# A Mamba and expert block on one core: the octet jobs of B transposes, states and state products one slot later, x activated ahead of the octet's silus

## The chip, the cores and the metric

The kernel runs on one core of a Trainium2 chip. The core has five engines with instruction streams of their own: TensorE (PE in the profile, PEld for its weight loads), VectorE (DVE), ScalarE (ACT), GpSimd (POOL) and SyncE (SP, which issues the DMAs). They meet only at semaphores: an instruction waits until a counter has reached a value, and everything behind it on its engine waits with it. The metric is the device time of one execution in microseconds, lower is better.

## The reference

The input is 16 sequences of 256 tokens with 256 channels. Layer one normalises the input and puts it through a Mamba-2 block (32 heads of 8 channels, state 64, chunks of 128 tokens), adds the normalised result to the input; layer two is a choice of two feed-forward experts for each token, in the same frame. What matters here is the Mamba block:

```
proj = u @ W_in.T                           # x (256), B (2048), C (2048) channels, z, A
xBC  = silu(conv_b + sum(xp[:, w:w+L] * conv_w[:, w] for w in range(4)))   # 4 taps along time
x, B, C = split(xBC)
L        = exp(segsum(A))                   # within a chunk of 128 tokens
Y_diag   = einsum('bclhn,bcshn,bhcls,bcshp->bclhp', C, B, L, X)
states   = einsum('bclhn,bhcl,bclhp->bchpn', B, decay_states, X)
Y_off    = einsum('bclhn,bchpn,bhcl->bclhp', C, states_before, exp(A_cumsum))
out      = rmsnorm((Y_diag + Y_off + D*X) * silu(z)) @ W_out.T
```

With two chunks in a sequence only the first chunk hands a state on, and only the second gets a product of C and state.

## The kernel before

Sequences are worked on in eight pairs (512 tokens); the code of one pair is a body. All engines run the same loop over 32 slots, and each engine's code says what it does in slot n. A slot projects one tile of 128 channels (B tiles in even slots, C tiles in odd ones; slots 0 and 1 project a tile of x as well): `project` on TensorE (line 928, six matmuls of 512 columns in two groups of three, one group for each half of the input channels), then `newest_tap` on ScalarE (line 1188), then three `taps` on VectorE (line 1610). There are two banks p_proj, so the projection of a tile waits for the last tap of the tile two before it. The very first projection of a body waits instead, for each half of the input, for the count of VectorE's finished takes (line 936); the last job that VectorE takes in a body before are the two halves of the normalised, transposed input (XH0+ and XH1+, `take_norm`, line 1562).

Eight tiles (4 of B and 4 of C) make an octet of eight heads. When the last tap of eight tiles is done, ScalarE puts them through the silu in two slots (n % 8 = 1 and 2, `silu_pairs`, line 1211). Then, for each octet q, come five jobs in five slots that follow each other (`octet_of`, line 49, and `slot_jobs`, line 54): two of B transposes (BT, `b_transposes`), one of states (ST, `chunk_states`), one that transposes the states (SX), and one that multiplies C by the states (YO, `y_from_state`). The job itself is TensorE's, in slot n; what comes out is taken out of its bank in slot n + 1: by ScalarE for BT (into b_tok) and ST (into st_x), by VectorE for SX (into states, `take_states`, line 1601) and YO (into y_off, `take_y_off`, line 1627). GpSimd adds y_off to xd (`add_off`, line 1430). The last octet of a body (q = 3) has its jobs in slots 2 to 6 of the next body, with a "-" in their names.

All such jobs share three banks p_t in turn, in the order of one list for a body (`JOBS`); a job waits until the job three before it in the list has been taken. `take`, `wait_taken` and `taken_before` count places in this list.

Beside this, head g = n - 11 is mixed in slot n: scores for two heads on TensorE (odd slots, line 980), VectorE's `mix` with the decay (line 1622), and for every four heads a quad of matmuls into p_y (slots n % 4 = 0, ahead of the projection, line 995). Decays are made by GpSimd (`decay_exponents`, lines 1386 and 1390) and exponentiated by ScalarE (line 1242); there are eight buffers for them, so GpSimd waits for the quad that frees one.

x itself (two tiles) is activated by ScalarE in slot 9 (`silu_x`, line 1219) and transposed early on TensorE in slot 10 (XD), for the states.

Of the kernel before, what the change touches and what calls it, by code (L numbers as in the profile page):

```python
# [12 lines left out]
P = 128  # L13
BATCH, SEQ, DM = 16, 256, 256
HEADS, NSTATE, HDIM, TAPS = 32, 64, 8, 4
PAIRS = BATCH // 2
# [6 lines left out]
QUADS, QH, QT = 4, 8, 8  # L23
SLOTS = 2 * NT
# [29 lines left out]
def slot_jobs(n, first):  # L54
    jobs = ["XH0+", "XH1+"] if n == SLOTS - 1 else [f"ZA{c}" for c in za_blocks(n)]
    q, v, tag = octet_of(n)
    if not (tag and first):
        if v in (0, 1):
            jobs.append(f"BT{q}{v}{tag}")
        if v in (2, 3):  # L60
            jobs.append(f"{'ST' if v == 2 else 'SX'}{q}{tag}")
    if n == NEXT:
        jobs.append("XD")
    if n in X_TOKENS:
        jobs.append(f"XT{X_TOKENS.index(n)}")
    if v == 4 and not (tag and first):
        jobs.append(f"YO{q}{tag}")
    if n == 13 and not first:
        jobs.append("YH1-")
    if n == 29:  # L70
        jobs.append("YH0")
    if n in (4, 5):
        jobs.append("CST" if n == 4 else "CSK")
    if not first and n in OUT_JOBS:
        jobs.append(OUT_JOBS[n])
    return jobs


NEXT = LAG - 1
X_TOKENS = (14, 30)  # L80
OUT_JOBS = {15: "YT0-", 17: "OP0-", 18: "YT1-", 20: "OP1-"}
JOBS = {first: sum((slot_jobs(n, first) for n in range(SLOTS)), []) for first in (True, False)}
# [492 lines left out]
def mamba_block(nc, w_hi, w_lo, u_in, xh_hi, xh_lo, w_up, w_down, u, w_tiles, w_za, z_bias, conv_w, conv_b, d_skip, rms_w, w_out, mats, pick, marks, cs_dram, x1_dram, b_up, b_down, w_gate, out):  # L575


    with ExitStack() as ctx:
# [182 lines left out]
        def octet(n, i):  # L761

            if not 0 <= n < SLOTS:
                return None, None, None, None
            q, v, tag = octet_of(n)
            if i == 0 and tag or i == PAIRS and not tag:
                return None, None, None, None
            return (i - 1 if tag else i), q, v, tag

        def tile_of(n):  # L770

            return n % (2 * QT)
# [136 lines left out]
        def _(pe):  # L909
# [179 lines left out]
            def heads_and_octets(n, i):  # L1089

                now = heads_at(n, i)
                if now and now[0] < PAIRS and now[1] % 2 == 0:
                    scores(*now)
                if i < PAIRS:
                    for c in za_blocks(n)[1:]:
                        project_za(i, c)
                ii, q, v, tag = octet(n, i)
                if v in (0, 1):
                    b_transposes(ii, q, v, i, tag)
                if v == 2:  # L1100
                    chunk_states(ii, q, i, tag)
                if v == 3:
                    state_transposes(ii, q, i, tag)
                if n == NEXT and i < PAIRS:
                    early_transposes(i)
                if n in X_TOKENS:
                    x_transposes(i, X_TOKENS.index(n))
                if v == 4:
                    y_from_state(ii, q, i, tag)
# [77 lines left out]
        def _(act):  # L1187
# [58 lines left out]
            def copy_out(dst, t):  # L1246
                nc.scalar.activation(dst, t, ACT.Copy).then_inc(s_tdone["act"], 1)  # L1247
# [39 lines left out]

            def take_octet(n, i):

                ii, q, v, tag = octet(n - 1, i)  # L1290
                if v in (0, 1):
                    copy_out(b_tok[:, v], take(f"BT{q}{v}{tag}", i)[:])
                if v == 2:
                    copy_out(st_x[:], take(f"ST{q}{tag}", i)[:, 0:2 * P])

            def squares(i):
                wait_taken(act, "YH1-", i + 1)
# [5 lines left out]
            def one_pass(i):  # L1303
                first = i == 0
                for n in range(SLOTS):
                    for head in last_heads(n, i) + (early_heads(n, i) if n % QH == 0 else []):
                        decays(*head)
                    if n == 3:
                        softplus(i)
                    take_octet(n, i)  # L1310
                    if n == NEXT + 1:
                        take_early_x(i)
                    if n - 1 in X_TOKENS:
                        take_x(i, X_TOKENS.index(n - 1))
                    if n == 6:
                        take_cs_beyond(i)
                    if n in (12, 24):
                        take_off(i, n // HALF)
                    if n < XT:
                        newest_tap(i, 2 * n)  # L1320
                    newest_tap(i, seq(n), n)
                    for head in early_heads(n, i) if n % QH else []:
                        decays(*head)
                    if n % QT in (1, 2):
                        q, h = (n // QT - 1) % QUADS, n % QT - 1
                        if n > QT or not first:
                            silu_pairs(i if n > QT else i - 1, q, h)
                        if n == QT + 1:
                            silu_x(i)
                        if n == 2 * QT + 2:  # L1330
                            silu_z(i)
                    if not first and n == 2 * QT:
                        squares(i - 1)
# [34 lines left out]
        def _(pool):  # L1368
# [60 lines left out]

            def add_off(n, i):  # L1430

                ii, q, v, tag = octet(n - 1, i)
                if v == 4:
                    wait_taken(pool, f"YO{q}{tag}", i)
                    if q % 2 == 0:
                        pool.wait_ge(s_xd, ii * 2 + q // 2 + 1)
                    else:
                        pool.wait_ge(s_xadd, ii * 4 + q)
                    later = xd[:, q // 2].rearrange("p (b c l) -> p b c l", b=2, c=2)[:, :, 1]
                    pool.tensor_tensor(later, later, y_off[:].rearrange("p (b l) -> p b l", b=2), ALU.add).then_inc(s_xadd, 1)  # L1440
# [17 lines left out]
            def one_pass(i):  # L1458
                first = i == 0
                for n in range(SLOTS):  # L1460
                    exponents_at(n, i)
                    if n == NEXT + 1:
                        x_decayed(i)
                    if n in (12, 13):
                        x_skipped(i, n - 12)
                    add_off(n, i)
                    if not first:
                        if n == 23:
                            pow_of(rstd2[:], ve2[:], s_ln2pow, s_ln2, i * 9, i)
                        if n in (24, 25):  # L1470
                            norm_out(i - 1, n - 24)
                        if n == 26:
                            add_residual(i - 1)
                    if n == 27:
                        pow_of(rstd[:], ve[:], s_lnpow, s_ln, i * 13 + 22, i)
                    if n in (28, 29):
                        norm_apply(i + 1, i, (0, 1) if n == 28 else (2, 3))
# [17 lines left out]
        def _(dve):  # L1495
# [180 lines left out]

            def take_octet(n, i):

                ii, q, v, tag = octet(n - 1, i)
                if v == 3:  # L1680
                    take_states(ii, q, i, tag)
                if v == 4:
                    take_y_off(ii, q, i, tag)

            def takes(n, i):
                for c in za_blocks(n - 1):
# [158 lines left out]
```

## Time and profile before

| | |
|---|---|
| time before, median of 3 runs | 1263.66 us (1261.48 to 1264.63) |
| profiled execution: its time, and its span | 1262.04 us, 1260.2 us |
| mean granted TensorE clock | 0.976 of full |
| PE busy | 1071.9 us, 85% |
| DVE busy | 1020.0 us, 81% |
| ACT busy | 784.0 us, 62% |
| POOL busy | 743.0 us, 59% |
| chain that ended last | PE 29%, ACT 23%, POOL 20%, DVE 14%, issue 10% |

The span is the time from the first to the last instruction; the execution's own time is a little longer. A busy share is a mean over the Mamba stage (eight bodies, to about 1000 us) and the experts after it. The chain of work that ended last is followed back from the end, at each step to what released the waiting instruction; here it passes through all four computing engines.

### The profile page before, as it was taken

Reading aid. Unit: us, or ns where it says so; the run is one execution under the profiler, and the core shown is the slowest. Engines: PE = TensorE matmul, PEld = TensorE weight load, DVE = VectorE, ACT = ScalarE, POOL = GpSimd, SP = SyncE. Lnnn points to the kernel's source line nnn. Section 1 sums busy time; section 2 is a strip of 40 time slices with the busy share of each in tenths; the row PEclk is TensorE's granted clock in tenths of the full one; section 3 lists DMA queues with packets and bytes.
Section 4 is the critical chain, followed back from the end, with each engine's and each line's share of the span. In section 5 each row is a group of like instructions: output and inputs, shape, how many; then the busy total and the mean of one; then the engine's idle time right before and its main releaser. Section 6 shows DMA issues by size and latency. Waiting matters only on the chain.

```text
span 1260.2 us, 24759 instructions
## 1 busy us (share of the span) xinstructions
PE 1071.9 (85%) x9264; PEld 841.8 (67%) x9264; DVE 1020.0 (81%) x1889; ACT 784.0 (62%) x1166; POOL 743.0 (59%) x800
## 2 busy tenths in 40 slices
PE   3798889888888888888888888888888789999996
PEld 3566666666666666666666666666666568899995
DVE  7888889888988898789878988889888754776564
ACT  3576676666666666667667666666676662554452
POOL 1167446754685559455936593659365826667765
PEclk9899999999999999899999999999999888999998
DMA  5222123222321332123212221223222431113111
GB/s 206 78 85 68 68 87 109 68 68 95 117 68 54 104 108 80 55 95 102 85 51 96 100 84 62 101 85 104 72 86 70 137 91 35 50 51 89 62 35 50
DMA packets 53415, 104.29 MB, mean 83 GB/s; under 512 B 4656, under 2 KB 35760, under 8 KB 52784
## 3 DMA queue, kind: packets, MB, share of 16 engines
q1 hardware_dynamic: 53296, 102.71, 24.4%
q8 instruction: 74, 1.21, 0.4%
q14 instruction: 45, 0.37, 0.1%
HBM read 93.78 MB, written 8.91 MB: 81 GB/s over the span
## 4 chain that ended last, share of the span: by engine, by line
PE 29%; ACT 23%; POOL 20%; DVE 14%; issue 10%; DMA 2%; POOLq 0%; SPq 0%; ACTq 0%; DVEq 0%
PE p_proj L913 7%; POOL decay L1386 7%; ACT bc L1217 6%; PE p_proj L269 6%; DVE bc L1619 6%; ACT bc L1208 5%; POOL decay L1390 4%; PE p_g L269 3%; POOL u_norm L1446 3%; PE p_g L990 3%; ACT L1217 2%; ACT L1244 2%; PE p_t L269 2%; POOL u_norm L1455 2%; ACT b_tok L1247 2%
## 5 line engine op out<-in xcount | busy, mean ns | idle before, releaser
L1619 DVE SCALAR_TENSOR_TENSOR bc<-p_proj,cw,bc 128x510 f32<-128x510 f32 (+2 forms) x768 | 561.0, 740 | 120.4 <-ACT bc L1208 113.8
L1386 POOL TENSOR_TENSOR decay<-cs_rows,cs_tok 128x512 f32<-128x512 f32 x256 | 269.7, 1054 | 208.8 <-PE p_y L1006 165.0
L1208 ACT ACTIVATE bc<-p_proj,cb,cw 128x512 f32<-128x512 f32 x256 | 197.5, 771 | 157.9 <-PE p_proj L913 157.9
L913 PE MATMUL p_proj<-xh_hi,w_hi 128*128 128x512 f32 x544 | 244.0, 449 | 59.2 <-DVE bc L1619 42.5
L1244 ACT ACTIVATE decay<-decay 128x512 f32<-128x512 f32 x256 | 158.8, 627 | 146.5 <-POOL decay L1390 144.9
L913 PE MATMUL p_proj<-xh_hi,w_lo 128*128 128x512 f32 x544 | 217.6, 400 | 0.0
L913 PE MATMUL p_proj<-xh_lo,w_hi 128*128 128x512 f32 x544 | 217.4, 400 | 0.0
L1390 POOL TENSOR_SCALAR_AFFINE_SELECT decay<-decay 128x512 f32<-128x512 f32 x256 | 164.5, 642 | 59.6 <-POOL decay L1386 59.6
L1625 DVE TENSOR_TENSOR decay<-p_g,decay 128x512 f32<-128x512 f32 x256 | 174.2, 681 | 12.9 <-PE p_g L990 12.8
L913 PEld LDWEIGHTS p_proj<-xh_hi,w_hi 128*128 128x128 f32 x544 | 103.7, 191 | 121.0 <-DVE bc L1619 69.7
L990 PEld LDWEIGHTS p_g<-bc 64*128 64x128 f32 x2048 | 128.4, 191 | 79.1 <-issue 78.8
L990 PE MATMUL p_g<-bc 64*128 64x128 f32 x2048 | 152.0, 288 | 32.7 <-DVE decay L1625 32.4
L1217 ACT ACTIVATE bc<-bc 128x1024 f32<-128x1024 f32 x128 | 127.9, 1049 | 0.4
L913 PEld LDWEIGHTS p_proj<-xh_hi,w_lo 128*128 128x128 f32 x544 | 104.3, 192 | 24.9
L913 PEld LDWEIGHTS p_proj<-xh_lo,w_hi 128*128 128x128 f32 x544 | 104.7, 193 | 12.4
L1440 POOL TENSOR_TENSOR xd<-xd,y_off 128x256 f32<-128x256 f32 x32 | 23.5, 734 | 94.4 <-DVE y_off L1634 94.4
L477 DVE TENSOR_TENSOR w_lo<-xT,w_hi 128x512 fp32r<-128x512 f32 x64 | 48.8, 762 | 34.0 <-ACT w_hi L363 33.8
L1006 PE MATMUL p_y<-decay,x_pad 128*32 128x128 f32 x2048 | 69.4, 276 | 0.0
L1027 PE MATMUL p_t<-mats_sb,bc 128*128 128x128 f32 x256 | 43.3, 294 | 23.7 <-ACT bc L1217 23.7
L358 ACT ACTIVATE xT<-p_proj,bu 128x512 f32<-128x512 f32 x64 | 44.1, 688 | 31.0 <-PE p_proj L269 28.4
L1006 PEld LDWEIGHTS p_y<-decay,x_pad 128*32 128x32 f32 x2048 | 52.2, 110 | 10.0 <-issue 6.7
L1027 PEld LDWEIGHTS p_t<-mats_sb,bc 128*128 128x128 f32 x256 | 28.4, 146 | 40.6 <-issue 21.2
(168 smaller groups left out, 2042.1 us busy)
## 6 DMA issues: line engine op xcount, KB each, us to landing
cs_rows<-sums SPq DMA_DIRECT2D x128, 512.0 KB, 3.7
bc<-w_tiles SPq DMA_DIRECT2D x4, 1088.0 KB, 8.5
x_in<-u SPq DMA_DIRECT2D x8, 512.0 KB, 5.2
z_raw<-u SPq DMA_DIRECT2D x8, 512.0 KB, 4.0
x_dram<-u_norm SPq DMA_DIRECT2D x8, 512.0 KB, 3.3
x_in<-x_dram SPq DMA_DIRECT2D x8, 512.0 KB, 4.3
bc<-x_dram SPq DMA_DIRECT2D x8, 512.0 KB, 4.9
out<-bc SPq DMA_DIRECT2D x7, 512.0 KB, 3.2
```

Of the source, the lines that this page charges most:

```text
L269: r = nc.tensor.matmul(out_, x, y, start=(first and m == 0), stop=(last and m == 2))
L913: r = nc.tensor.matmul(out, x, y, start=(k == 0 and m == 0), stop=(last and m == 2))
L990: r = nc.tensor.matmul(p_g[e][:, c * P:(c + 1) * P], bc[rows, tb, c * P:(c + 1) * P], bc[rows, tb + 1, c * P:(c + 1) * P], start=True, sto ...
L1006: r = nc.tensor.matmul(p_y[32 * k:32 * (k + 1), c * P:(c + 1) * P], x_pad[:, at:at + 32], decay[:, (QUAD * t + k) % NL, c * P:(c + 1) * P] ...
L1027: r = nc.tensor.transpose(t[:, (2 * j + b) * P:(2 * j + b + 1) * P], bc[:, tb, 2 * b * P:(2 * b + 1) * P], ident)
L1208: nc.scalar.activation(dst, p_proj[m % 2][:], ACT.Identity, bias=cb[:, m:m + 1], scale=cw[:, m, TAPS - 1:TAPS]).then_inc(s_tap3, 1)
L1217: nc.scalar.activation(v, v, ACT.Silu).then_inc(s_silu, 1)
L1244: nc.scalar.activation(decay[:, g % NL], decay[:, g % NL], ACT.Exp).then_inc(s_exp, 1)
L1386: pool.tensor_tensor(v, row, cs_tok[:, i % 2, :, g].unsqueeze(2).broadcast_to([P, NBC, P]), ALU.subtract).then_inc(s_sub, 1)
L1390: pool.affine_select(out=v, in_=v, compare_op=ALU.is_ge, fill=-1e30, base=0, pattern=[[0, NBC], [1, P]], channel_multiplier=-1).then_inc(s ...
L1619: nc.vector.scalar_tensor_tensor(out=d3[:, :, shift:], in0=src[:, :, :SEQ - shift], scalar=cw[:, m, w:w + 1], in1=d3[:, :, shift:], op0=AL ...
L1625: nc.vector.tensor_tensor(decay[:, g % NL], p_g[g % 2][:], decay[:, g % NL], ALU.mult).then_inc(s_m, 1)
```

## The change

The jobs of an octet stand one slot later on TensorE, and so do their takes on ScalarE and VectorE and GpSimd's add: `NEXT` is 11 and not 10. YO2 so comes to stand in slot 31, and what takes it stands in slot 0 of the next body (`octet_behind`). The early transposes of x stay in slot 10 under a name of their own, `XD_SLOT`. ScalarE's `silu_x` stands ahead of the two silus of slot 9 and not behind them, and its second `take_off` (the e_off of the body's second half) in slot 25 and not 24.

```diff
-    if n == NEXT:
+    if n == XD_SLOT:
         jobs.append("XD")
...
-NEXT = LAG - 1
+NEXT = LAG
+XD_SLOT = LAG - 1
...
+        def octet_behind(n, i):
+
+            body = i if n else i - 1
+            ii, q, v, tag = octet(n - 1 if n else SLOTS - 1, body) if body >= 0 else (None,) * 4
+            return body, ii, q, v, tag
...
-                if n == NEXT and i < PAIRS:
+                if n == XD_SLOT and i < PAIRS:
                     early_transposes(i)
...
             def take_octet(n, i):

-                ii, q, v, tag = octet(n - 1, i)
+                body, ii, q, v, tag = octet_behind(n, i)
                 if v in (0, 1):
-                    copy_out(b_tok[:, v], take(f"BT{q}{v}{tag}", i)[:])
+                    copy_out(b_tok[:, v], take(f"BT{q}{v}{tag}", body)[:])
...
-                    if n == NEXT + 1:
+                    if n == XD_SLOT + 1:
                         take_early_x(i)
...
-                    if n in (12, 24):
+                    if n in (12, 25):
                         take_off(i, n // HALF)
...
+                    if n == QT + 1:
+                        silu_x(i)
                     if n % QT in (1, 2):
                         q, h = (n // QT - 1) % QUADS, n % QT - 1
                         if n > QT or not first:
                             silu_pairs(i if n > QT else i - 1, q, h)
-                        if n == QT + 1:
-                            silu_x(i)
...
             def take_octet(n, i):

-                ii, q, v, tag = octet(n - 1, i)
+                body, ii, q, v, tag = octet_behind(n, i)
                 if v == 3:
-                    take_states(ii, q, i, tag)
+                    take_states(ii, q, body, tag)
                 if v == 4:
-                    take_y_off(ii, q, i, tag)
+                    take_y_off(ii, q, body, tag)
```

`take_octet` stands once for ScalarE and once for VectorE; GpSimd's `add_off` and `x_decayed` change in the same way. The wait of a body's first projection (line 936 before) is not touched.

The order of the instructions shows what this moves. First VectorE where one body ends and the next begins, before; L1634 is the take of YO2, L1558 and L1560 the two halves of the normalised input, L1619 the taps, L1625 the mix:

```order
L1634 TENSOR_TENSOR y_off<-p_t,e_off 128x256
L1619 SCALAR_TENSOR_TENSOR bc<-p_proj,cw,bc 128x2x253
L1558 CAST xh_hi<-p_t 128x512
L1560 TENSOR_TENSOR xh_lo<-p_t,xh_hi 128x512
L1558 CAST xh_hi<-p_t 128x512
L1560 TENSOR_TENSOR xh_lo<-p_t,xh_hi 128x512
L1619 SCALAR_TENSOR_TENSOR bc<-p_proj,cw,bc 128x2x255
L1625 TENSOR_TENSOR decay<-p_g,decay 128x512
L1619 SCALAR_TENSOR_TENSOR bc<-p_proj,cw,bc 128x2x254
L1619 SCALAR_TENSOR_TENSOR bc<-p_proj,cw,bc 128x2x253
L1625 TENSOR_TENSOR decay<-p_g,decay 128x512
L1619 SCALAR_TENSOR_TENSOR xT<-p_proj,cw,xT 128x2x255
```

And the same place after (all lines of the code behind line 780 are 7 higher there):

```order
L1626 SCALAR_TENSOR_TENSOR bc<-p_proj,cw,bc 128x2x253
L1565 CAST xh_hi<-p_t 128x512
L1567 TENSOR_TENSOR xh_lo<-p_t,xh_hi 128x512
L1565 CAST xh_hi<-p_t 128x512
L1567 TENSOR_TENSOR xh_lo<-p_t,xh_hi 128x512
L1626 SCALAR_TENSOR_TENSOR bc<-p_proj,cw,bc 128x2x255
L1632 TENSOR_TENSOR decay<-p_g,decay 128x512
L1626 SCALAR_TENSOR_TENSOR bc<-p_proj,cw,bc 128x2x254
L1626 SCALAR_TENSOR_TENSOR bc<-p_proj,cw,bc 128x2x253
L1632 TENSOR_TENSOR decay<-p_g,decay 128x512
L1641 TENSOR_TENSOR y_off<-p_t,e_off 128x256
L1626 SCALAR_TENSOR_TENSOR xT<-p_proj,cw,xT 128x2x255
```

The take of YO2 has moved from ahead of the normalised input to behind it, past three taps of tile 33 and two mixes.

TensorE around slots 6 to 8, where octet 3 of the body before ends: L1052 is SX, L1064 is YO, L990 the scores, L1006 the quad into p_y. Before:

```order
L1064 MATMUL p_t<-bc,states 64x128 x8
L913 MATMUL p_proj<-xh_hi,w_hi 128x512
L913 MATMUL p_proj<-xh_lo,w_hi 128x512
L913 MATMUL p_proj<-xh_hi,w_lo 128x512
L913 MATMUL p_proj<-xh_hi,w_hi 128x512
L913 MATMUL p_proj<-xh_lo,w_hi 128x512
L913 MATMUL p_proj<-xh_hi,w_lo 128x512
L990 MATMUL p_g<-bc 128x128 x8
L1006 MATMUL p_y<-decay,x_pad 32x128 x16
```

After:

```order
L1059 MATMUL p_t<-mats_sb,st_x 128x128 x2
L920 MATMUL p_proj<-xh_hi,w_hi 128x512
L920 MATMUL p_proj<-xh_lo,w_hi 128x512
L920 MATMUL p_proj<-xh_hi,w_lo 128x512
L920 MATMUL p_proj<-xh_hi,w_hi 128x512
L920 MATMUL p_proj<-xh_lo,w_hi 128x512
L920 MATMUL p_proj<-xh_hi,w_lo 128x512
L997 MATMUL p_g<-bc 128x128 x8
L1071 MATMUL p_t<-bc,states 64x128 x8
L1013 MATMUL p_y<-decay,x_pad 32x128 x16
```

YO has moved from ahead of the projection of slot 7 to between that slot's scores and the quad of slot 8.

ScalarE in slots 2 to 5 (L1217 the silu, L1236 and L1239 the softplus, L1208 the newest tap, L1244 decays, L1247 copies out of a bank). Before:

```order
L1239 ACT_TABLE_LOAD
L1239 ACTIVATE a_abs<-a_abs 128x128
L1247 ACTIVATE b_tok<-p_t 128x512
L1208 ACTIVATE bc<-p_proj,cb,cw 128x512
L1244 ACT_TABLE_LOAD
L1244 ACTIVATE decay<-decay 128x512
L1247 ACTIVATE b_tok<-p_t 128x512
L1208 ACTIVATE bc<-p_proj,cb,cw 128x512
L1244 ACTIVATE decay<-decay 128x512
L1247 ACTIVATE st_x<-p_t 128x256
```

After:

```order
L1246 ACT_TABLE_LOAD
L1246 ACTIVATE a_abs<-a_abs 128x128
L1215 ACTIVATE bc<-p_proj,cb,cw 128x512
L1251 ACT_TABLE_LOAD
L1251 ACTIVATE decay<-decay 128x512
L1254 ACTIVATE b_tok<-p_t 128x512
L1215 ACTIVATE bc<-p_proj,cb,cw 128x512
L1251 ACTIVATE decay<-decay 128x512
L1254 ACTIVATE b_tok<-p_t 128x512
L1215 ACTIVATE bc<-p_proj,cb,cw 128x512
```

The first b_tok copy has left the place between softplus and the tap of slot 3, and each copy after it stands ahead of the next slot's tap.

## Rows read from the trace of the kernel before

**Rows 1.** The waits between 133.75 and 998.4 us, seven bodies: total, times, longest.

```profile
POOL decay L1386 <- PE p_y L1006: 148.5, 29, 12.7
...
DVE bc L1619 <- ACT bc L1208: 99.7, 104, 3.5
...
PE p_proj L913 <- DVE bc L1619: 34.4, 69, 1.4
...
PE p_t L1043 <- ACT b_tok L1247: 24.7, 21, 3.0
...
PE p_t L1027 <- ACT bc L1217: 18.8, 27, 0.9
```

**Rows 2.** Stretches from one body's first projection to the next.

```profile
core 0: us, PE busy (x) PEld busy (x) DVE busy (x) ACT busy (x) POOL busy (x), PEclk, DMA share, GB/s
133.75:257.77 124.02, 107.48 (x986) 80.81 (x982) 107.47 (x191) 82.53 (x123) 74.21 (x85) 0.97 0.24 80
...
380.36:502.88 122.52, 104.69 (x986) 78.88 (x982) 107.34 (x191) 82.94 (x124) 74.76 (x86) 1.00 0.26 85
502.88:628.03 125.15, 107.48 (x987) 80.63 (x983) 107.39 (x192) 83.04 (x124) 74.78 (x86) 0.97 0.25 84
628.03:752.58 124.55, 106.28 (x987) 79.90 (x983) 107.82 (x191) 82.92 (x124) 74.77 (x86) 0.99 0.24 84
```

**Rows 3.** Timeline at one body start, 752.58: start us, length us, engine, line, operation.

```profile
753.38 0.40 PE L913 MATMUL p_proj<-xh_hi,w_hi 128*128 128x512 f32 x1
...
753.84 0.39 PE L913 MATMUL p_proj<-xh_hi,w_lo 128*128 128x512 f32 x1
...
754.86 0.68 DVE L1625 TENSOR_TENSOR decay<-p_g,decay 128x512 f32<-128x512 f32 x1
...
755.59 0.76 ACT L1208 ACTIVATE xT<-p_proj,cb,cw 128x512 f32<-128x512 f32 x1
...
756.39 2.31 DVE L1619 SCALAR_TENSOR_TENSOR xT<-p_proj,cw,xT 128x510 f32<-128x510 f32 x3 [0.85 <-ACT xT L1208]
...
758.75 0.50 PE L913 MATMUL p_proj<-xh_hi,w_hi 128*128 128x512 f32 x1 [1.31 <-DVE xT L1619]
```

**Rows 4.** Groups by line and shape: busy us, mean ns, idle before.

```profile
L1440 POOL TENSOR_TENSOR xd<-xd,y_off 128x256 f32<-128x256 f32 x32 | 23.5, 734 | 94.4 <-DVE y_off L1634 94.4
...
L1607 DVE COPY states<-p_t 64x64 f32<-64x64 f32 x64 | 13.9, 217 | 0.4
...
L1634 DVE TENSOR_TENSOR y_off<-p_t,e_off 128x256 f32<-128x256 f32 x32 | 13.3, 415 | 1.3 <-PE p_t L1064 1.3
...
L1247 ACT ACTIVATE st_x<-p_t 128x256 f32<-128x256 f32 x32 | 12.0, 375 | 0.2
```

**Rows 5.** The timeline in slots 3 and 4 of that body.

```profile
773.28 0.58 ACT L1247 ACTIVATE b_tok<-p_t 128x512 f32<-128x512 f32 x1
773.76 0.77 ACT L1208 ACTIVATE bc<-p_proj,cb,cw 128x512 f32<-128x512 f32 x1
...
774.57 0.75 DVE L1619 SCALAR_TENSOR_TENSOR bc<-p_proj,cw,bc 128x510 f32<-128x510 f32 x1 [3.51 <-ACT bc L1208]
...
777.10 0.64 PE L1043 MATMUL p_t<-b_tok,x_dec 128*32 128x128 f32 x16 [2.98 <-ACT b_tok L1247]
```

**Rows 6.** The timeline in slots 6 to 9 of that body.

```profile
783.62 1.09 PE L1064 MATMUL p_t<-bc,states 128*64 128x128 f32 x16
...
786.23 1.16 PE L990 MATMUL p_g<-bc 64*128 64x128 f32 x16
787.32 1.08 PE L1006 MATMUL p_y<-decay,x_pad 128*32 128x128 f32 x32
...
791.89 0.75 DVE L1619 SCALAR_TENSOR_TENSOR bc<-p_proj,cw,bc 128x510 f32<-128x510 f32 x1 [1.10 <-ACT bc L1208]
```

**Rows 7.** The timeline in slot 30 of that body.

```profile
867.22 0.63 ACT L1244 ACTIVATE decay<-decay 128x512 f32<-128x512 f32 x1 [2.45 <-POOL decay L1390]
867.75 0.76 ACT L1208 ACTIVATE bc<-p_proj,cb,cw 128x512 f32<-128x512 f32 x1
...
868.78 1.39 DVE L1619 SCALAR_TENSOR_TENSOR bc<-p_proj,cw,bc 128x506 f32<-128x506 f32 x2
```

More of the change, by code:

```diff
@@ L1288, in take_octet @@
             def take_octet(n, i):
-                ii, q, v, tag = octet(n - 1, i)
+                body, ii, q, v, tag = octet_behind(n, i)
                 if v in (0, 1):
-                    copy_out(b_tok[:, v], take(f"BT{q}{v}{tag}", i)[:])
+                    copy_out(b_tok[:, v], take(f"BT{q}{v}{tag}", body)[:])
                 if v == 2:
-                    copy_out(st_x[:], take(f"ST{q}{tag}", i)[:, 0:2 * P])
+                    copy_out(st_x[:], take(f"ST{q}{tag}", body)[:, 0:2 * P])
             def squares(i):
@@ L1430, in add_off @@
             def add_off(n, i):
-                ii, q, v, tag = octet(n - 1, i)
+                body, ii, q, v, tag = octet_behind(n, i)
                 if v == 4:
-                    wait_taken(pool, f"YO{q}{tag}", i)
+                    wait_taken(pool, f"YO{q}{tag}", body)
                     if q % 2 == 0:
@@ L1461, in one_pass @@
                     exponents_at(n, i)
-                    if n == NEXT + 1:
+                    if n == XD_SLOT + 1:
                         x_decayed(i)
@@ L1677, in take_octet @@
             def take_octet(n, i):
-                ii, q, v, tag = octet(n - 1, i)
+                body, ii, q, v, tag = octet_behind(n, i)
                 if v == 3:
-                    take_states(ii, q, i, tag)
+                    take_states(ii, q, body, tag)
                 if v == 4:
-                    take_y_off(ii, q, i, tag)
+                    take_y_off(ii, q, body, tag)
             def takes(n, i):
```

## Prediction

> **What bounds the kernel now.** I read the busy shares first (the table above), then the waits of seven bodies, then the bodies one by one, then the timeline where an octet meets a projection. The busy shares show no full engine. The waits show a ring [rows 1]: VectorE waits for ScalarE's newest tap (99.7 us in seven bodies, 14.2 a body), TensorE waits for VectorE's last tap before the next projection (34.4), GpSimd for the p_y quads that free decay buffers (148.5). Of the octets' own waits on TensorE, at which the change aims, the two large ones are 18.8 (B transposes for the silu) and 24.7 (states for the b_tok copy), 43.5 in all or 6.2 a body. The bodies [rows 2] last 122.52 us where TensorE has its full clock, with VectorE busy 107.34 (88%) and TensorE 104.69 (85%). So VectorE is the fullest engine, its work doesn't change, and what TensorE stops waiting for is gained only where VectorE was idle because of it.
>
> **The body's first projection: a wait that the change adds.** project(i, 0) waits for a count of VectorE's finished takes: all of the bodies before, less one, for its first three matmuls, and all for its second three. Before, the last two takes of a body are the two halves of the next body's normalised input, which is what is meant. After, YO2 is the last job of slot 31, its take stands in slot 0 of the next body, and the count is the same; so the second three matmuls now wait for the y_off multiplication of YO2. On VectorE that stands behind the last tap of tile 33 and a mix (the rows of the change show both). The price from the timeline of one body start [rows 3]: the second three start at 753.38 and the last of them ends at 753.84 + 0.39 = 754.23. The mix ends at 754.86 + 0.68 = 755.54, y_off takes 0.415 [rows 4], so they would start at about 755.96, 2.58 later. ScalarE covers part of this: it took that tile only at 755.59, having waited for GpSimd's decays, 1.36 after the end. What is left is 2.58 - 1.36 = 1.22, and VectorE, which already waited 0.85 for that tap and did its three taps in a row after it, starts them 1.22 later; y_off itself (0.42) lies in that wait. Behind the waiting matmul stand on TensorE ZA0, the next two projections and all else; the projection at 758.75 waited 1.31 for those very taps, so it moves by what they move. From there to the softplus everything hangs on the same ring, and no idle stretch of VectorE takes it up: the next large one, 3.51 [rows 5], is itself ScalarE's chain that starts from these projections. Seven body starts: 7 x 1.22 = +8.5. Bounds: 0 if GpSimd's decays come still later than they do, 7 x 2.58 = 18 if ScalarE is no longer late.
>
> **The octets: the waits go, the gain is handed back at the quads.** The worst is slot 4 [rows 5]: TensorE idles 2.98 for the second b_tok copy, because ScalarE does softplus with its tables, a b_tok copy (773.28), the tap (773.76), a table, a decay and the next copy. After, the first copy leaves slot 3, so the tap comes 0.48 earlier (773.76 - 773.28), and VectorE, which idled 3.51 for it, too. The states matmul stands a slot later, so TensorE reaches the next projections early. But YO3 moves from slot 6 to slot 7, between the scores and the p_y quad of slot 8 [rows 6]. Before: YO3 783.62, scores 786.23, quad 787.32. After, VectorE's mix of slot 6, which the scores need, is 0.48 earlier by the tap and 0.43 by the two state copies (2 x 0.217 [rows 4]) that have left slot 6, so the scores stand at about 785.3. The mix has then just ended; VectorE does its middle tap (0.74, a row of [rows 5] for one of the same kind) and the state copies, until 786.4 to 786.5; YO3's matmuls need these and take 1.09, and the quad starts at about 787.5, no earlier than now. GpSimd's exponents, which wait for it, ScalarE's decay and VectorE's next tap (1.10 idle) hang on the quad: gain nothing. The same order stands before the quads of slots 16 and 24, where scores, products and quad now follow one another; I take nothing there either. The 0.58 of each b_tok copy [rows 5] only changes its slot on ScalarE. Silu_x ahead of the two silus is nothing: the same three activations stand ahead of the next tap, and its 1.04 delays only silus that are needed a slot later than before.
>
> One place loses. GpSimd's add for YO1 (0.734; it had idled 94.4 in all ahead of 32 of these [rows 4]) moves behind the exponents of slot 24 and there delays the residual chain, which GpSimd works off without a pause; ScalarE waits 2.45 for it in slot 30 [rows 7]. There the st_x copy (0.375 [rows 4], about 0.28 net of overlap) now also stands between that decay and the tap. The tap ends at 867.75 + 0.76 = 868.51 before, so 1.0 later at 869.5; VectorE got to it at about 868.78 + 0.70 = 869.48 (the second of two taps), and without the state copies (now in slot 31) at 869.0. So it loses 0.5 in each of the seven bodies that have a residual: +3.5. Bounds: -0.48 at each of four octets of eight bodies (-15.4) if the lead outlives the quads; -50 (eight times 6.2) would need VectorE busy 107.3 of 116.3, 92%, and I give it almost nothing; above, +1 a body (+8).
>
> **TensorE's clock.** The bodies of 124.02, 125.15 and 124.55 [rows 2] are those in which it fell to half after the 2.98 us idle of slot 4 (the granted clock of these bodies is 0.97, 0.97 and 0.99 of full, 1.2 GHz for a few microseconds and 2.4 else; 1.00 in the body of 122.52): together 1.50 + 2.63 + 2.03 = 6.2 over 122.52. After, that idle is cut in two, the transposes of BT31 and then the cumsums: I take all 6.2 off. But between the two halves of the first projection there is now an idle of up to 2.58 in each of seven bodies. That can cost between nothing and the same three falls; I take half, +3. Net -3.2.
> [...]
>
> **Sum.** Against the profiled execution, 1262.0 (span 1260.2 and 1.8 around it): +8.5 + 3.5 - 3.2 = +8.8, so 1270.8. The median of the runs is 1.6 above the profiled one, so 1272.5, 0.7% slower. A measurement of this kernel can tell about 0.3% (3.8 us) from no change.
>
> **Rivals.**
> First, faster: the lead outlives the quads. For it: the lead at slot 4 is real, and 43.5 us of waits go. Against: the exponents are made only after a quad, and GpSimd (148.5 in all) and VectorE (1.10 at slot 9) wait there now. Decided by whether the quads of slots 8, 16 and 24 come earlier within the body; from 0.3 us a quad on it wins over the first projection. Time: -15.4 + 8.5 - 6.2 + 3 = -10, 1253.5. Chance 0.18.
> Second, no change: ScalarE's tap of x at the body start is late anyway. For it: it came to that tile 1.36 after TensorE had it ready, held by decays that GpSimd makes, and GpSimd becomes later, not earlier. Then the first projection costs about 0.5 a body: 3.5 + 3.5 - 3.2 = +4, and with a small lead left about 0: 1264. Chance 0.18.
> Third, the clock: the new idle halves it in all seven bodies. 7 x 2.05 (the mean of the three excesses) = 14.4 in place of 3: +20, 1284. For it three falls of seven behind 2.98; against it four that did not fall, and the new one is shorter. Chance 0.1.
> That the change does not move what it says is excluded by the order of the instructions.
> The forecast itself: 0.54.
>
> **Numbers.** 1272.5 is the likeliest; its own range 1266 to 1280. With the rivals the range is 1252 to 1285, which leaves out about one in ten on each side. Slower by over 0.3%: the forecast's 0.54 less a little, and the third rival, 0.63. Within: 0.18. Faster: 0.19.
>
> **What would show it.** Right: a new wait of TensorE's p_proj for VectorE's y_off of about 2.5 us, seven times; VectorE's first tap of xT about 1.2 later than it would be; B transposes and states nearly without waits on TensorE, and in their place more waits of p_proj for VectorE's taps; GpSimd's wait for p_y as long as before; VectorE's idle for ScalarE at 14 a body or more; all seven bodies near 124 us. Wrong: no wait at the first projection, or ScalarE's tap of x still waiting for GpSimd and not for TensorE; quads of slots 8 and 16 that come earlier against the body's start; bodies under 122 us.

## The result and the profile after

The changed kernel takes 1284.38 us (median; 1282.68 to 1286.91) against 1264.14 for the kernel before (now of four runs): 1.0163 times as long, with a 95% interval of 1.0136 to 1.0191. The forecast was 1272.5; the sign is right and the loss is 20 us and not 8.8. The profiled execution took 1282.68 with a span of 1280.9, that is 20.7 more than the span before, and its mean granted clock is 0.974 against 0.976. Lines of the code behind line 780 stand 7 lower in the changed kernel (L913 is now L920, L1006 is L1013, L1634 is L1641). Where falls of TensorE's clock are counted below, they are those of the one profiled execution of a kernel, and other executions of the same kernel differ in them: that of before ran from 1258.16 us at a mean granted clock of 0.981 to 1269.71 us at 0.970.

The waits in the seven bodies from 134.04 us on, in the changed kernel (engine, operation and line <- what it waited for: us in total, times, longest), to be laid beside [rows 1]:

```profile
POOL decay L1393 <- PE p_y L1013: 240.1, 36, 14.5
...
ACT bc L1215 <- PE p_proj L920: 111.2, 91, 3.0
DVE bc L1626 <- ACT bc L1215: 108.8, 101, 3.0
...
PE p_g L997 <- DVE decay L1632: 52.2, 64, 1.7
PE p_proj L920 <- DVE bc L1626: 46.6, 77, 1.4
...
PE p_proj L920 <- DVE y_off L1641: 16.5, 7, 2.4
PE p_t L961 <- DVE sp L1598: 15.7, 7, 2.2
...
PE p_t L1071 <- DVE states L1614: 7.6, 7, 1.2
```

The two waits at which the change aims, of TensorE for the silu and for the b_tok copies (43.5 in [rows 1]), are gone. Four others stand in their place: the first projection for y_off, seven times, 16.5; the cumulative sums of slot 4 for VectorE's softplus, seven times, 15.7; more waiting for VectorE's taps (46.6 for 34.4); and, the largest, the scores for VectorE's mix (52.2 for 24.3). The last stood so before:

```profile
PE p_g L990 <- DVE decay L1625: 24.3, 28, 1.5
```

VectorE waits 108.8 for ScalarE where it waited 99.7.

The bodies one by one (window in us, length, busy us and instruction count of each engine, granted clock, DMA share, GB/s), to be laid beside [rows 2]:

```profile
core 0: us, PE busy (x) PEld busy (x) DVE busy (x) ACT busy (x) POOL busy (x), PEclk, DMA share, GB/s
134.04:260.16 126.12, 105.47 (x986) 80.34 (x983) 107.92 (x191) 82.77 (x122) 74.37 (x85) 0.99 0.25 79
260.16:386.15 125.99, 105.50 (x987) 80.33 (x983) 107.94 (x191) 83.41 (x123) 74.64 (x86) 0.99 0.25 83
386.15:513.12 126.97, 105.72 (x986) 80.17 (x983) 107.94 (x191) 83.39 (x123) 74.63 (x86) 0.99 0.25 82
513.12:640.97 127.85, 107.08 (x986) 81.42 (x983) 108.11 (x191) 83.40 (x123) 74.63 (x86) 0.97 0.26 82
```

No body keeps the full clock (2.4 GHz) throughout, and none is under 125.9, where the body at full clock before was 122.52. The records place the falls to half (1.2 GHz): at the first projection's wait, or up to 1.6 us behind its end, in five of seven bodies, and behind the wait for the softplus (slots 4 and 5) in four; nine in all. Before there were four: in slot 4 of three bodies, twice as long in that of 125.15 as in the others, and a second one 102.5 us into the body of 124.02.

The start of the body of 386.15, one of the two in which the clock held there (start us, length us, engine, line, operation, idle before), to be laid beside [rows 3]:

```profile
386.15 0.50 PE L920 MATMUL p_proj<-xh_hi,w_hi 128*128 128x512 f32 x1
...
386.97 1.52 DVE L1626 SCALAR_TENSOR_TENSOR bc<-p_proj,cw,bc 128x508 f32<-128x508 f32 x2
...
388.41 0.68 DVE L1632 TENSOR_TENSOR decay<-p_g,decay 128x512 f32<-128x512 f32 x1
389.00 0.41 DVE L1641 TENSOR_TENSOR y_off<-p_t,e_off 128x256 f32<-128x256 f32 x1
...
389.47 0.50 PE L920 MATMUL p_proj<-xh_hi,w_hi 128*128 128x512 f32 x1 [2.36 <-DVE y_off L1641]
...
390.56 0.78 ACT L1215 ACTIVATE xT<-p_proj,cb,cw 128x512 f32<-128x512 f32 x1 [1.58 <-PE p_proj L920]
...
391.37 2.31 DVE L1626 SCALAR_TENSOR_TENSOR xT<-p_proj,cw,xT 128x510 f32<-128x510 f32 x3 [1.95 <-ACT xT L1215]
...
411.80 1.89 PE L961 MATMUL p_t<-mats_sb,sp 128*32 128x128 f32 x8 [2.25 <-DVE sp L1598]
...
413.62 0.80 PE L920 MATMUL p_proj<-xh_hi,w_hi 128*128 128x512 f32 x1
```

The second three matmuls of the projection wait 2.36 for y_off; ScalarE's first tile of x waits 1.58 for that matmul and no longer for GpSimd; VectorE's three taps wait 1.95 where they waited 0.85. The last two rows are slot 4 of the same body: an idle of 2.25 before the cumulative sums, and behind it a projection matmul of 0.80 where one at full clock takes 0.40 to 0.50.

### The profile page after: what moved, and what is told of

Its sections match the earlier page's. It is cut to its first block, busy times and chain, and to the rows that moved or that the text cites. A ratio compares the mean times of both kernels' runs of the same rounds, so it can differ in the third digit from the quotient of the medians.

```text
span 1280.9 us, 24759 instructions
## 1 busy us (share of the span) xinstructions
PE 1070.1 (84%) x9264; PEld 846.8 (66%) x9264; DVE 1025.1 (80%) x1889; ACT 787.2 (61%) x1166; POOL 744.0 (58%) x800
## 4 chain that ended last, share of the span: by engine, by line
PE 39%; DVE 19%; ACT 18%; issue 11%; POOL 10%; DMA 2%; POOLq 0%; ACTq 0%; SPq 0%; DVEq 0%
PE p_proj L920 11%; DVE bc L1626 8%; ACT bc L1215 6%; PE p_proj L270 6%; PE p_g L997 5%; ACT bc L1224 4%; POOL decay L1393 4%; PE p_y L1013 4%; DVE decay L1632 4%; PE p_g L270 3%; POOL decay L1397 2%; ACT L1224 2%; PE p_t L270 2%; PE p_t L1071 2%; PE p_t L920 2%
## 5 line engine op out<-in xcount | busy, mean ns | idle before, releaser
L1393 POOL TENSOR_TENSOR decay<-cs_rows,cs_tok 128x512 f32<-128x512 f32 x256 | 269.0, 1051 | 300.8 <-PE p_y L1013 257.9
L920 PE MATMUL p_proj<-xh_hi,w_hi 128*128 128x512 f32 x544 | 244.3, 449 | 87.6 <-DVE bc L1626 59.7
L920 PE MATMUL p_proj<-xh_hi,w_lo 128*128 128x512 f32 x544 | 219.0, 403 | 0.0
L920 PE MATMUL p_proj<-xh_lo,w_hi 128*128 128x512 f32 x544 | 218.8, 402 | 0.0
L920 PEld LDWEIGHTS p_proj<-xh_hi,w_hi 128*128 128x128 f32 x544 | 105.1, 193 | 154.4 <-DVE bc L1626 95.6
L920 PEld LDWEIGHTS p_proj<-xh_hi,w_lo 128*128 128x128 f32 x544 | 105.0, 193 | 24.9
L920 PEld LDWEIGHTS p_proj<-xh_lo,w_hi 128*128 128x128 f32 x544 | 105.8, 194 | 12.5
L1013 PE MATMUL p_y<-decay,x_pad 128*32 128x128 f32 x2048 | 70.0, 278 | 0.0
L1013 PEld LDWEIGHTS p_y<-decay,x_pad 128*32 128x32 f32 x2048 | 52.7, 111 | 11.5 <-issue 9.8
L270 PE MATMUL p_proj<-xh_hi,w_hi 128*128 128x512 f32 x128 | 54.0, 422 | 1.2 <-ACT xT L359 1.2
L1409 POOL TENSOR_TENSOR rstd<-ve,mhalf 128x4 f32<-128x4 f32 x17 | 17.6, 1035 | 57.8 <-DVE ve L1682 54.4
L270 PE MATMUL p_proj<-xh_lo,w_hi 128*128 128x512 f32 x128 | 51.0, 398 | 0.0
```

Source lines behind the costliest of these rows:

```text
L270: r = nc.tensor.matmul(out_, x, y, start=(first and m == 0), stop=(last and m == 2))
L920: r = nc.tensor.matmul(out, x, y, start=(k == 0 and m == 0), stop=(last and m == 2))
L1013: r = nc.tensor.matmul(p_y[32 * k:32 * (k + 1), c * P:(c + 1) * P], x_pad[:, at:at + 32], decay[:, (QUAD * t + k) % NL, c * P:(c + 1) * P] ...
L1393: pool.tensor_tensor(v, row, cs_tok[:, i % 2, :, g].unsqueeze(2).broadcast_to([P, NBC, P]), ALU.subtract).then_inc(s_sub, 1)
```

## The experiments

Theory A: the loss is the first projection's wait, plus the clock falls behind two idle times, plus the quads of slots 8, 16 and 24, ahead of which an octet's products now stand. Its rivals are told with each run. All ratios are against the kernel before.

**One part undone: the first projection waits for its own two takes.**

```
-                    if m == 0:
+                    if m == 0 and i == 0:
                         pe.wait_ge(s_tdone["dve"], taken_before("dve", i) + k + 1 - KT)
+                    if m == 0 and i != 0:
+                        wait_taken(pe, f"XH{k}+", i - 1)
```

> The changed kernel, but the first projection of a body waits for the two takes that it reads (XH0+ and XH1+) and no longer for a count that ends with the octet's y_off. Theory A (the wait at the body's start is a loss of its own): in the changed kernel the bodies that keep full clock there start their first projection 1.41 us later within the body, and five of seven also lose about 1.05 us because the granted clock halves behind that wait; so 7 x 1.41 + 5 x 1.05 = 15 us less, about 1269 us, with the projection's wait for VectorE near the 1.1 us of before and no half-clock window at a body's start. Rival B (the loss is set by the later octets at the quads of products, and the wait only moves it forward): what is won at the start is waited for again at the first quad of slot 8; no more than 3 us less, 1281 to 1285 us.

Measured: 1263.37 us, ratio 0.9997 (0.9979 to 1.0014). The whole loss goes, 21 us. Of its bodies, those at full clock last 123.1 (the third, at 123.68, is longer by about 0.6, as it is in the runs with filled idle times below; why stays open):

```profile
259.96:383.06 123.10, 104.15 (x986) 79.31 (x983) 107.82 (x191) 83.28 (x123) 74.63 (x86) 1.00 0.25 85
383.06:506.74 123.68, 104.19 (x986) 79.35 (x982) 107.78 (x191) 83.28 (x123) 74.62 (x86) 1.00 0.25 85
506.74:629.83 123.09, 104.17 (x987) 79.34 (x983) 107.83 (x191) 83.29 (x123) 74.64 (x86) 1.00 0.26 85
629.83:754.59 124.76, 105.67 (x986) 80.47 (x982) 108.00 (x191) 83.27 (x123) 74.64 (x86) 0.99 0.25 84
```

No half-clock window stands at a body's start any more. Rival B falls: what is won at the start is not waited for again. It is 6 us more than Theory A expected, for two reasons: the wait is worth 1.7 a body against this kernel (below), and only two bodies still fall in slot 5, where four fell in slots 4 and 5, although the idle before the cumulative sums is the same (15.7 in seven bodies, 2.2 the longest).

**One part alone: only octet 2's products with the state one slot later.**

```
-    if v == 4 and not (tag and first):
+    if v == 4 and q != 2 and not (tag and first):
         jobs.append(f"YO{q}{tag}")
+    if n == SLOTS - 1:
+        jobs.append("YO2")
```

(and the same on TensorE, VectorE and GpSimd)

> The kernel before, with one part of the change alone: the products with the state of octet 2 (YO2) are issued one slot later on TensorE, and taken on VectorE at the start of the next body, so that the first projection's count ends with that take. All other octets stay. Theory A: the new wait alone makes most of the changed kernel's loss: 7 x 1.41 = 10 us for the wait, 5 us for a clock that falls behind it, less up to 6 us if the falls of slot 4 go: 1273 to 1279 us. Rival B (the loss belongs to the octets' later takes in the slots after): no more than 3 us over the kernel before, 1264 to 1267 us.

Measured: 1282.28, ratio 1.0143 (1.0120 to 1.0165): 18 us of the change's 20 come from this one move, a little more than Theory A's upper end. Bodies without a fall at the start run 1.44 behind the kernel before from slot 1 on. And the clock falls eleven times: at four body starts, and in slots 4 and 5 of all seven bodies, where the kernel before, with the same 2.98 us idle, fell in three:

```profile
260.38:387.03 126.65, 106.89 (x987) 80.93 (x983) 107.59 (x191) 83.17 (x124) 74.80 (x85) 0.97 0.25 83
387.03:512.70 125.67, 105.98 (x987) 79.85 (x983) 107.46 (x191) 83.04 (x124) 74.81 (x85) 0.99 0.25 83
```

**The same move, with the projection's own waits.** The two edits above together, on the kernel before.

> The kernel before with octet 2's products with the state one slot later (as in the run that cost 18 us), but with the first projection waiting for its own two takes (XH0+, XH1+) alone. Theory A (all of those 18 us are the count's wait, 7 x 1.44 = 10, and the clock that falls in more bodies behind it, 8): the kernel before again, 1261 to 1267 us, with two or three half-clock windows in the bodies instead of eleven. Rival B (the later take of YO2 itself makes VectorE late for the tiles that follow): the projection's wait goes, but VectorE's first tiles stay late by the 0.9 us that the take lasts, so 6 us over before or more, 1270 to 1274 us.

Measured: 1265.33, ratio 1.0014 (0.9997 to 1.0031), no change. The later take itself costs nothing that the noise lets one see; the count's wait and what hangs on it cost the 18. The second half of Theory A's text missed: not two or three half-clock windows (falls to half) are left in the bodies but seven, six of them behind the idle of slot 4, and none at a body's start. So how often the clock falls behind one and the same idle is not a constant of that idle.

**The quads of products ahead of the octet's products with the state.**

```
                 if v == 4:
+                    ahead = quad_at(n + 1, i) if n + 1 < SLOTS else quad_at(0, i + 1)
+                    if ahead:
+                        mix_quad(*ahead)
+                        quads_done.add(ahead)
                     y_from_state(ii, q, i, tag)
...
-                    if quad:
+                    if quad and quad not in quads_done:
                         mix_quad(*quad)
```

> The changed kernel, but on TensorE the quad of products (p_y) that stood right behind an octet's products with the state stands ahead of them, as it stood ahead of them in time in the kernel before. Theory A (the quads of slots 8, 16 and 24 come 0.54, 0.38 and 0.57 us later because the products with the state, and their wait for VectorE's take of the states, stand in front of them): 7 x 1.49 = 10 us less, about 1274 us, and GpSimd's wait for p_y falls from 257.9 us toward the 165.0 of before. Rival B (the quads are late for their own inputs, so their order on TensorE counts for nothing): 1281 to 1287 us, GpSimd's wait for p_y unchanged within 15 us.

Measured: 1273.28, ratio 1.0077 (1.0052 to 1.0102), the 11 us of Theory A. Its other sign missed: GpSimd's wait for p_y went from 257.9 to 239.5 only. The reason stands in the rows of GpSimd's own waits. In the kernel before it also waited 94.4 for y_off ahead of its adds [rows 4], which stood ahead of the exponents in its queue; 165.0 and 94.4 are 259.4. After, that second wait is 0.6, and the whole of it is booked at the exponents:

```profile
POOL decay L1393 <- PE p_y L1013: 257.9, 41, 14.5
```

So this total says nothing of the quads. (In the seven bodies alone it is 148.5 and 89.8 before, and 240.1 after.)

**Both edits together.**

> Both edits together on the changed kernel: the first projection waits for its own two takes, and the quads of products stand ahead of the octets' products with the state. Apart, the first took 21 us off and the second 11. Theory A (two losses in different places of the body, each of its own): they add, 1284 - 21 - 11 = 1252 us, 0.9% below the kernel before. Rival B (one loss seen twice: the pipeline can't run ahead of what sets the body's length): 1261 to 1264 us, no gain over the first edit alone.

Measured: 1242.96, ratio 0.9829 (0.9813 to 0.9845): 1.7% faster than the kernel before, and 9 us better than the sum of the two. Rival B falls. Two things account for most of the 9. The first is the clock: with the quads moved alone, it fell 14 times in the bodies (at all seven starts, five times in slot 5, twice in slots 24 and 25), against nine in the changed kernel and two with the first edit alone; together it falls five times, where seven would be left if the changes added: two falls, up to 3 us. So the 11 us of the quads alone were a net of more, and their closeness to Theory A's 10 was in part luck. The second is the body itself, here at full clock:

```profile
255.16:375.43 120.27, 103.86 (x985) 79.28 (x983) 108.02 (x191) 83.87 (x123) 74.72 (x86) 1.00 0.26 87
```

Without the first projection's wait the quads' order takes 2.8 off a body (123.10 to 120.27). With the wait it takes 2.1 off, judged by bodies with one fall each, at the start (125.99 to 123.88 in the body at 510.11 of the run with the quads alone). Seven times 0.7 is 5 us. Half of it is a lead at the body's start that the wait hides: slot 1 begins at 5.55 with both edits and at 5.90 with the first alone, but no earlier than in the changed kernel (8.66) with the quads alone.

The timeline of slot 7 and 8 in a body that starts at 497.53:

```profile
530.07 1.16 PE L999 MATMUL p_g<-bc 64*128 64x128 f32 x16 [0.79 <-DVE decay L1640]
531.16 1.08 PE L1015 MATMUL p_y<-decay,x_pad 128*32 128x128 f32 x32
532.18 1.09 PE L1073 MATMUL p_t<-bc,states 128*64 128x128 f32 x16
```

and with the first edit alone, in the body that starts at 506.74:

```profile
539.60 1.16 PE L999 MATMUL p_g<-bc 64*128 64x128 f32 x16 [0.81 <-DVE decay L1634]
540.70 1.09 PE L1073 MATMUL p_t<-bc,states 128*64 128x128 f32 x16
541.72 1.08 PE L1015 MATMUL p_y<-decay,x_pad 128*32 128x128 f32 x32
```

Counted from the body's start, the quad stands at 33.63 in the first and at 34.98 in the second; in the kernel before it stood at 34.74 (787.32 - 752.58, [rows 6]). The scores are early in both: 32.54 and 32.86, against 33.65 before. The octet's move does give a lead of 0.8 to 1.1, and the products, when they stand ahead of the quad, take all of it.

The start of the first projection of a slot, in us from the start of the body, in bodies where the clock does not fall (of the changed kernel there is none; its row is a body with one fall at its start):

| | slot 8 | slot 16 | slot 24 | slot 31 | next body |
|---|---|---|---|---|---|
| before (752.58) | 35.75 | 64.29 | 93.00 | 117.00 | 122.80 |
| changed (260.16) | 38.89 | 67.77 | 97.08 | 120.00 | 125.99 |
| own takes (506.74) | 35.99 | 64.87 | 94.18 | 117.10 | 123.08 |
| own takes, quads ahead (255.16) | 35.67 | 63.65 | 90.94 | 114.28 | 120.27 |

**The idle at the body's start filled with work.** The first three matmuls of the first projection are run three times over, and then for good; the repeats' results are overwritten.

```
+                    for _ in range(3 if m == 0 and k == 0 and i != 0 else 0):
+                        split3(p_proj[m % 2][:], w_hi[:, k, cols], w_lo[:, k, cols], xh_hi[:, k], xh_lo[:, k], k, True)
                     r = split3(p_proj[m % 2][:], w_hi[:, k, cols], w_lo[:, k, cols], xh_hi[:, k], xh_lo[:, k], k, k == KT - 1)
```

> The changed kernel with work added: the first three matmuls of the first projection of a body (those that read XH0+) run three times over before they run for good, which fills TensorE for about 2 us while it waits for VectorE's y_off; the repeats' results are overwritten. Theory A (the idle time is what lets the clock fall there): the half-clock windows at body starts go, the wait itself stays, and the time drops by about 5 x 1.05 = 5 us to 1279; if windows at slot 5 follow in their place, 1.5 us each come back. Rival B (the clock falls there for the work that came before, whatever stands in the gap): as many windows at body starts, and 1284 us or some us more.

Measured: 1279.63, ratio 1.0127 (1.0106 to 1.0147), 4.7 us less than the changed kernel. TensorE's wait for y_off shrinks to what the repeats don't fill, and every half-clock window at a body's start goes; but now six of seven bodies have one in slots 4 and 5, behind an idle that is as long as ever:

```profile
PE p_t L963 <- DVE sp L1600: 15.7, 7, 2.2
...
PE p_proj L920 <- DVE y_off L1643: 2.2, 7, 0.3
```

**Both idle times filled.** As above, and the B transposes ahead of the cumulative sums repeated three times as well.

```
-                for j in range(2):
+                for j in [0, 1] * (4 if q == 3 and h == 1 else 1):
```

> The changed kernel with both of its long idle times of TensorE filled with repeated work: the first three matmuls of the first projection (three times over) and the four B transposes that stand ahead of the cumulative sums in slot 4 (three times over); the repeats' results are overwritten. With the first alone filled, the five half-clock windows at body starts went and six of seven bodies had one at slot 5. Theory A (idle time lets the clock fall): no half-clock window between 130 and 1000 us, and 9 x 1.2 = 11 us less than the changed kernel, 1273 us; less if the added transposes reach beyond the 2.25 us that they fill. Rival B (a fall comes once in a body, wherever the work leaves room): windows appear in other slots, and the time stays at 1279 to 1284 us.

Measured: 1272.95, ratio 1.0067 (1.0051 to 1.0084), 11 us less than the changed kernel for work added. Between 130 and 1000 us no half-clock window is left. Rival B falls. The bodies with both idle times filled, and, behind them, two of the run with the first alone (the body without and one with the fall in slot 5):

```profile
135.02:259.82 124.80, 107.52 (x1007) 82.16 (x1004) 107.86 (x191) 82.81 (x122) 74.39 (x85) 1.00 0.24 80
259.82:384.63 124.81, 107.59 (x1008) 82.15 (x1004) 107.85 (x191) 83.42 (x123) 74.65 (x86) 1.00 0.25 84
```

```profile
136.45:261.25 124.80, 106.30 (x996) 80.94 (x992) 107.80 (x191) 82.76 (x122) 74.39 (x85) 1.00 0.24 80
261.25:387.58 126.33, 107.74 (x995) 81.93 (x991) 107.91 (x191) 83.40 (x123) 74.64 (x86) 0.99 0.24 83
```

These bodies price the parts apart. At full clock the changed kernel's body is 124.8, with the first projection's wait in it; without that wait it is 123.1: 1.7. A fall at the start makes 126.0 of 124.8: 1.2. A fall in slot 5 makes 126.33 of 124.80: 1.5.

**Both edits, and slot 4's idle filled.**

> The two edits of the run beside it (own takes, quads ahead) and the four B transposes ahead of the cumulative sums run three times over, which fills the last long idle time of TensorE in a body. Theory A (idle time lets the clock fall): what half-clock windows the two edits leave at slot 5 go, about 1.5 us each; with two to six of them left 3 to 9 us below the run beside it, 1243 to 1250 us. Rival B: windows stay or move, no difference beyond 2 us.

Measured: 1238.88, ratio 0.9800 (0.9783 to 0.9817), the fastest of all, 4 us below the run without the fill. The windows of slots 4 and 5 go; but slots 24 and 25, where one stood, now have three (95.5 us into the body, in three of seven; one there costs about 0.6, 120.83 for 120.28), so that the gain stays under half of the upper figure of Theory A, and Rival B has a part in it.

**One part alone: x activated ahead of the pair of tiles.** On the kernel before.

```
+                    if n == QT + 1:
+                        silu_x(i)
                     if n % QT in (1, 2):
...
-                        if n == QT + 1:
-                            silu_x(i)
```

> The kernel before, with one part of the change alone: ScalarE activates xT ahead of the pair of tiles, and no longer behind it, at the head of its group of slot 5. Theory A: ScalarE's order inside one group is all that changes, and its readers are not late: within 2 us of the kernel before, 1262 to 1266 us. Rival B (the pair of tiles is what the next scores wait for, and the activation of xT now stands ahead of it): 0.6 us in each of eight bodies, 5 us more, 1268 to 1270 us.

Measured: 1262.06, ratio 0.9985 (0.9970 to 1.0000). No difference beyond the noise; Rival B falls.

## Why the prediction was right in sign and short in size

The difference of the two spans is 20.7. By the runs above it is made of these terms, beside those of the prediction:

| term | predicted | measured | from |
|---|---|---|---|
| the first projection's wait | 7 x 1.22 = +8.5 | 7 x 1.7 = +12 | 124.8 against 123.1 |
| octets, quads, slot 30 | +3.5 | 7 x 0.57 = +4 | 123.1 against 122.52 [rows 2] |
| clock: falls of before | -6.2 | -6.2 | [rows 2] |
| clock: falls of after | +3 | 5 x 1.2 + 4 x 1.5 = +12 | the filled runs |
| sum | +8.8 | +22 | 20.7 in the spans |

**The step that failed is the clock's.** "I take all 6.2 off" rested on that idle being cut in two. It was cut, from 2.98 to 2.25, and that is not enough: slots 4 and 5 cost 6 again. And for the new idle of 2.36 the text took half of three falls; it let the clock fall at five of seven starts. Nor were the three excesses behind its 2.05 the price of three like falls: of the four that the records of before show, one lasted twice as long, and one stood 102.5 us into its body, far from slot 4. With both idle times filled by useless work the falls go and 11 us come back, so the idle times are the cause. A net -3.2 was in truth about +6, which is 9 of the 12 us that the sum fell short. The third rival (1284, given one chance in ten) had nearly the right time for half the right reason: it placed all of the clock's loss at the body starts, 14.4 at the price of 2.05 each, where it is 6 there, at 1.2, and 6 more in slots 4 and 5.

**The first projection's wait** was right in place, number and chain: seven waits for y_off, 2.36 where 2.58 was worked out, ScalarE's tap held by TensorE and not by GpSimd, VectorE's taps later. Its price was sized at 1.22, as if ScalarE's tap began with the end of the last matmul; it begins 0.12 behind it (390.56 against 390.04 + 0.40). The rows show VectorE 1.10 more idle at that tap (1.95 for 0.85), the projections 1.41 later than before in bodies without a fall there, and the body 1.7 longer than with the wait taken away. The 0.3 between the last two is a small lead at the body's start that the change gives and the wait hides (slot 1 begins at 5.90 with the own takes, at 6.18 before). Moving YO2 alone, with and without the wait (+18 and +1), shows that nothing else in the change matters as much.

**The octets' lead is handed back at the quads** is confirmed nearly to the number. The text put the scores of slot 8 at 785.3, that is 32.7 into the body, and the quad at 787.5, that is 34.9; with the wait taken away they stand at 32.86 and 34.98. It also named what does it, YO3's 1.09 between scores and quad, and the run with the quads ahead shows that this is so: slots 8, 16 and 24 start 0.3, 1.2 and 3.2 earlier. The text did not go on to ask what the other order would give. Its first rival, in which the lead outlives the quads, has the mechanism of that kernel, though not its time (1253.5, with the wait left in).

**Slot 30** was mis-placed. The loss of 0.5 a body there is not seen: from slot 24 to slot 31 the kernel with its own takes wins back 1.1 of the 1.2 that it is behind by slot 24. What then makes the body 0.3 to 0.6 longer is mostly slot 31 itself (5.98 from its first projection to the next body's, against 5.47 to 5.80 before in all bodies but the first). YO2's 1.09, which now stands there, is not the reason: with YO2 alone moved it is 5.59, the idle of 1.02 that the slot had before being gone, and with the quads ahead of the products it stays 5.99. What makes it longer stays open. The term of +3.5 was about right in size for another reason.

Of the signs named beforehand, the wait of 2.5 seven times, the waits for taps in place of the B transposes' and the idle of VectorE (108.8 in seven bodies, 15.5 a body) came true. "GpSimd's wait for p_y as long as before" did not (240.1 for 148.5), for the reason given above, and "all seven bodies near 124" did not: 126 to 128. Silu_x at nothing held, measured alone.

## What to carry to other kernels

A wait on a count of finished jobs means "all that is now listed ahead", and not the two jobs it was written for: when the list gains a job at its end, name the jobs that are read, which here was worth 21 us in a change that moved the work of four engines. Where a lead reaches a point that everything hangs on (here the quad of products), look at what stands right ahead of it in that engine's queue; work that nobody waits for there belongs behind it. The two edits together turned a change that cost 1.6% into a gain of 1.7%. Judge an edit that touches TensorE's idle times together with the falls of its clock in each body, since the gains of two edits need not add.

## What the hardware showed that was not expected

An idle of TensorE of 2.25 us was enough for the clock to fall to half behind it, and one of 2.36 too; and the same idle did so in some bodies and not in others: 2.25 us in four of seven bodies of the changed kernel, in two with the first projection's own takes, in six with the body's start filled; 2.98 us in three of seven before, in all seven when only YO2 was moved, and in six when the wait was taken from that. The Trainium skill (TensorE: Matmul & The Clock Gate, section "What's actually happening") says that the watch over the array's activity runs freely and does not start anew with the kernel, and that the moment of the clock's rise varies with where in it the first matmul lands. For the falls the traces fit this in so far as falls behind an unchanged idle differ between kernels whose bodies differ in length, but no run here tries that by itself. What decides in which body it falls stays open.

Repeated B transposes kept the clock up as well as repeated matmuls of a projection did: with them the idle before the cumulative sums went from 15.7 to 6.6 us in seven bodies, and the six falls behind it to none.
